# Two key projections one unit sooner, three outputs in another bank, and a norm's low part later, in an attention stage with 64 keys

## The diff under test

In the stage with 64 keys the key projections 2 and 3 are placed in units 1 and 3 (before: 2 and 4), behind the value projection; number 2 goes into bank 4, and ScalarE reads both behind the unit's exponential. The outputs placed in units 9, 14 and 15 go into bank 7 (before: 4). The second half of the low part of the next norm's chunk 0 goes from the end of unit 14 on VectorE to unit 15, right behind the subtraction there. Nothing changes in the stage with 128 keys (`own`).

```diff
-                plan(nxt, 0, (8, 8, 9, 12, 14), 9, (10, 10), (11, 13))
+                plan(nxt, 0, (8, 8, 9, 12, NU - 1), 9, (10, 10), (11, 13))
...
+            early_keys, out_low = ((), ()) if own else ((2, 3), (9, 14, 15))
...
-                elif r == 0 and more:
+                elif r == 0 and more and nh not in early_keys:
                     slots.put(u, ("kc", nh))
                 elif r == 1:
                     slots.put(u, ("v", h, 0))
+                    if h + 2 in early_keys:
+                        slots.put(u, ("kc", h + 2))
...
-                return BJ[i % 2] if own else BJ[use[0] == "out" or use == ("q", 1)]
+                if own:
+                    return BJ[i % 2]
+                return BJ[use[0] == "out" and u not in out_low or use in (("q", 1), ("kc", 2))]
...
+                    late = [use for use in uses_of[u][n_ahead:] if use[0] == "kc" and use[1] in early_keys]
                     for use in uses_of[u][n_ahead:2]:
-                        act_use(e, use)
+                        if use not in late:
+                            act_use(e, use)
                     e.wait_ge(sub_done, u + 1)
                     e.activation(t[u % 3], t[u % 3], ACT.Exp, scale=scale).then_inc(exp_done, 1)
...
-                    for use in uses_of[u][max(2, n_ahead):]:
+                    for use in late + uses_of[u][max(2, n_ahead):]:
                         act_use(e, use)
...
                                     ALU.subtract).then_inc(sub_done, 1)
+                    if u == NU - 1 and not own:
+                        for part in dve_parts.get(u, ()):
+                            dve_norm(e, *part)
                     if u >= 3 and not own:
                         dve_lo(e, u - 3)
...
-                    for part in dve_parts.get(u, ()):
+                    for part in dve_parts.get(u, ()) if own or u < NU - 1 else ():
                         dve_norm(e, *part)
```

More of the change, by code:

```diff
@@ L1370, in narrow @@
             n_uses = len(number)
-            uses_of = {u: slots.at.get(u, ()) for u in range(-1, NU + 7)}
+            uses_of = {u: slots.at.get(u, []) for u in range(-1, NU + 7)}
             def out_of(use):
```

## What the kernel has to compute

```python
def _L2_xattn_ref(hidden_states, encoder_hidden_states, mask, ...):   # H = 16 heads, HD = 16
    residual = hidden_states
    x = layer_norm(hidden_states, ln1_w, ln1_b)
    q = (x @ q_w + q_b)                        # split into heads
    k = (encoder_hidden_states @ k_w + k_b)
    v = (encoder_hidden_states @ v_w + v_b)
    scores = einsum('bhqd,bhkd->bhqk', q, k) * scale      # 64 keys per sequence
    attn = softmax(where(mask, scores, mask_value))
    out = einsum('bhqk,bhkd->bhqd', attn, v)   # heads joined again
    hidden = out @ cproj_w + cproj_b + residual
    y = gelu(layer_norm(hidden, ln2_w, ln2_b) @ fc_w + fc_b)
    return hidden + y @ proj_w + proj_b
```

## Baseline

| what | value |
|---|---|
| time, median of 3 runs | 1567.2 us (1566.74 to 1567.79) |
| the profiled execution's own time | 1566.58 us |
| its span in the profile | 1565.0 us |
| TensorE (PE) busy | 1525.1 us, 97% |
| VectorE (DVE) busy | 966.5 us, 62% |
| ScalarE (ACT) busy | 859.0 us, 55% |
| GpSimd (POOL) busy | 404.1 us, 26% |
| granted TensorE clock, mean | 0.997 |

### Profiler output for the unedited kernel

The page is one execution under the profiler, slowest core; times in us unless marked ns, Lnnn a source line. Parts: engine busy times, 40 slices in busy tenths (PEclk is TensorE's granted clock), DMA queues, the critical chain, the costliest instruction groups (busy, mean ns, idle before and its releaser), DMA issues. The chain is left out here.

```text
span 1565.0 us, 43030 instructions
## 1 busy us (share of the span) xinstructions
PE 1525.1 (97%) x18128; PEld 1350.7 (86%) x18128; DVE 966.5 (62%) x1985; ACT 859.0 (55%) x1624; POOL 404.1 (26%) x422
## 2 busy tenths in 40 slices
PE   8999999999999999999999999999999999999996
PEld 7998899888998998888988988988878888888864
DVE  7755555555587455555555676389996567865366
ACT  5544444444455444444444466577776567765476
POOL 1211011011124101101101214046763215542052
PEclk9999999999999999999999999999999999999998
DMA  5011011000011011000100000020002000000001
GB/s 207 36 35 36 1 36 35 2 35 35 2 36 35 2 35 36 28 9 35 35 2 29 28 2 28 1 83 2 5 26 82 1 28 3 29 3 28 9 20 55
DMA packets 18702, 46.04 MB, mean 29 GB/s; under 512 B 1456, under 2 KB 11712, under 8 KB 15568
## 3 DMA queue, kind: packets, MB, share of 16 engines
q1 hardware_dynamic: 14320, 39.07, 7.3%
q10 hardware_dynamic: 4192, 4.24, 0.8%
HBM read 39.11 MB, written 4.19 MB: 28 GB/s over the span
## 5 line engine op out<-in xcount | busy, mean ns | idle before, releaser
L175 PE MATMUL ps<-ch,W 128*128 128x512 f32 (+1 forms) x2592 | 597.9, 377 | 3.1 <-DVE W L243 1.3
L175 PEld LDWEIGHTS ps<-ch,W 128*128 128x128 f32 x2592 | 439.9, 188 | 84.6 <-issue 2.5
L175 PEld LDWEIGHTS ps<-W,split_arena 128*128 128x128 f32 x3084 | 392.0, 188 | 25.0 <-DVE split_arena L1094 4.5
L175 PE MATMUL ps<-W,split_arena 128*128 128x256 f32 x3084 | 406.4, 283 | 3.3 <-DVE split_arena L1094 2.5
L175 PE MATMUL ps<-W,ch 128*128 128x256 f32 x1632 | 223.8, 287 | 1.5 <-ACT arena L823 1.0
L175 PEld LDWEIGHTS ps<-W,ch 128*128 128x128 f32 x1632 | 203.8, 191 | 2.7 <-ACT arena L1562 1.4
L789 ACT ACTIVATE arena<-ps 64x256 f32<-64x256 f32 x256 | 97.0, 379 | 191.9 <-PE ps L702 188.9
L879 DVE TENSOR_REDUCE small<-ps 128x4 f32<-128x260 f32 x128 | 54.3, 424 | 209.0 <-PE ps L661 209.0
L210 POOL TENSOR_TENSOR arena<-arena 128x256 f32<-128x256 f32 x16 | 11.8, 738 | 587.0 <-PE ps L175 585.9
L839 ACT ACTIVATE arena<-ps,hbias 128x512 f32<-128x512 f32 x128 | 88.1, 688 | 121.9 <-PE ps L175 121.2
L964 DVE TENSOR_TENSOR arena<-ps,arena 128x512 f32<-128x512 f32 x128 | 88.0, 692 | 107.0 <-PE ps L175 106.7
(11 more groups left out here) (147 smaller groups left out, 1899.6 us busy)
## 6 DMA issues: line engine op xcount, KB each, us to landing
raw<-wpack SPq DMA_DIRECT2D x23, 1028.0 KB, 4.9
arena<-vb_in SPq DMA_DIRECT2D x16, 256.0 KB, 5.1
x_sb<-x_in SPq DMA_DIRECT2D x4, 512.0 KB, 8.4
arena<-ctxT SPq DMA_DIRECT2D x4, 512.0 KB, 9.3
spill<-x_sb ACTq DMA_DIRECT2D x1, 2048.0 KB, 10.8
arena<-spill ACTq DMA_DIRECT2D x1, 2048.0 KB, 9.2
arena<-ctx_tok SPq DMA_DIRECT2D x16, 128.0 KB, 2.1
out<-x_sb SPq DMA_DIRECT2D x7, 256.0 KB, 2.5
```

Source lines behind the costliest of these rows:

```text
L175: last = e.matmul(dst, lhs[a], rhs[b], start=start and n == 0, stop=stop and n == 2, skip_group_check=True)
```

## Measured

| | before | after |
|---|---|---|
| time, median of 8 runs each | 1566.86 us (1566.21 to 1568.30) | 1562.26 us (1561.96 to 1563.14) |
| the profiled execution's own time, its span | 1566.58 us, 1565.0 us | 1563.14 us, 1561.5 us |
| PE busy | 1525.1 us, 97% | 1525.8 us, 98% |

A forecast was written before the change was run, and what follows sets the result against it. The prediction took the matrix engine (PE) to set the pace in the 64-key stage. Gains of 1.9 + 0.6 + 1.0 + 0.4 = 3.9 us, less 0.3 us, gave 1563.6 us, range 1562.2 to 1565.8.

The forecast's parts named there:

- the price of sharing bank 7: Waits added in bank 7: 0.93 us for the third key projection behind the value projection, 0.3 us for outputs awaiting ScalarE.
- The start: First units, 64-key stage: moved key projections fill or remove PE stops of 2.83 us, less a new 0.93 us wait: 1.9 us.
- The output in unit 9: Output in bank 7 instead of 4: the transpose no longer waits for VectorE to empty its bank, 0.6 us gained.
- The output in unit 14: Transposes' second half still needs the low part ended at 1372.64, so they end near 1373.2, not 1374.2: 1.0 us gained.
- The norm's low part in unit 15: VectorE began its last maximum only behind this 0.96 us low part; moving it gains about 0.4 us more at the end.
- 0.3 us taken off for outputs that wait on ScalarE emptying the bank: Outputs moved to bank 7 now wait for ScalarE to empty it: 0.3 us deducted from the 3.9 us sum.
- Little given back later: PE is 97% busy and the next stage starts straight from it, so little of the gain should be lost.
- The strongest case for slower: Start's waits merely move; third key projection and three outputs wait 3.7 us against 2.0 us gained: 1568.9 us; slower chance 0.05.

## Afterwards

### Why the prediction was right in direction, and which of its steps failed

The forecast was 3.6 us off 1567.2 us, to 1563.6; measured were 4.6 us, 1566.86 to 1562.26 us, at the lower edge of its range (1562.2 to 1565.8). The main cause: TensorE sets the pace of this stage, and the change fills or removes its stops while its work stays the same. From the stage's first scores to the next norm's transposes TensorE is busy 125.27 us before and after, and the whole takes 129.16 us and not 133.39: 4.23 us of idle time went. Two parts do it and add up. With the key projections alone the stage takes 2.28 us less, with the three outputs in the projections' bank alone 1.94 us less. The third part, the norm's low part behind the last subtraction, adds nothing to them: put back alone, it leaves the stage at 129.05 us.

Two steps of the sum failed. The credit of 0.4 us for moving the norm's low part had the wrong wait: the move brought nothing. And the price of sharing bank 7 was too high: 0.93 us for the third key projection and 0.3 us for the outputs, where 0.57 us and no listed wait were measured. The second is why more was gained than forecast. The first does not show in the total, because unit 15 gained about as much by another cause, which is luck. Step by step:

- **The start, forecast 1.9 us: right in kind, 0.38 us too small.** The forecast summed TensorE's stops of 1.09, 0.93 and 0.81 us and took off a new one of 0.93 us for the third key projection behind the values' projection in one bank. That new stop measured 0.57 us, 0.36 us less. From the first scores to unit 5's scores the whole change gains 2.38 us; with the keys alone 2.28 us last to the end. Not in the sum were a new stop of 0.28 us for GpSimd and one of 0.16 us for ScalarE that moves from unit 3 to unit 5. The listed stops of before less those of after make 1.97 us of the 2.28; for the other 0.3 us no row shows a cause.
- **A bound that the start overlooked: GpSimd.** Its division of unit 1 ends 17.6 us after the first scores whatever the order of the key projections (17.61 before, 17.63 after), and the transposes in unit 3, which need it, cannot start sooner. They began at 18.04 us before and begin at 17.94 after. So arriving earlier is worth little there; what pays is getting one more projection done before that point. With the third key projection left in unit 4, TensorE waited 1.83 us for GpSimd, and unit 5's scores came at 26.86 us instead of 24.40. Of these 2.46 us, 0.99 are the projection that was no longer done ahead; 1.47 are a fall of TensorE's clock in the traced execution.
- **The output in unit 9, forecast 0.6 us: 0.76 us.** The trace of before showed 0.61 us of idle time; taking the stop away gave 0.15 us more than the idle time listed.
- **The output in unit 14, forecast 1.0 us: 0.83 us.** As forecast, only the first half of the transposes was freed; the second half waits 0.66 us for the values' low part.
- **The norm's low part in unit 15, forecast 0.4 us: failed.** The forecast read that VectorE began its last maximum only behind that low part, and credited the move with the gain of the last unit. Unit 15 did gain 0.42 us, but with the low part put back it gains 0.51 us, as with the outputs alone. The gain belongs to the output's bank: the 0.61 us that the transposes waited for VectorE to empty it are gone. What TensorE needs next from VectorE is not the maximum but the values' low part, and the norm's low part is ahead of it in both orders: the values' low part starts 91.24 us after the first scores with the whole change and 91.07 with the norm's low part back. The move of the low part on the otherwise unchanged kernel before was not run.
- **0.3 us taken off for outputs that wait on ScalarE emptying the bank: not there.** The three outputs show no such wait. In units 9 and 15 the values' matmuls run between the value projection and the output and just cover ScalarE's reading: in unit 15 it ends at 1374.48 us and the output starts at 1374.53. In unit 14 the output comes first, and the bank's last content was read a unit before.
- **Little given back later: right.** The 4.23 us are still there inside the next stage, about 130 us behind the first scores.

The strongest case for slower, that the start's stops merely move and four projections and outputs each wait 0.93 us, did not come: one of the four waits, 0.57 us.

### What to carry to other kernels

When the pacing engine has short stops, ask for each which event of another engine ends it, and whether that event moves when you arrive earlier: if not, put work of the pacing engine in front of it rather than hope to pass it. On an engine without gaps, moving a step helps only if it passes behind the instruction that someone waits for; compare the start of that instruction in both orders, not of the one next to the step. Before crediting parts of a change with their sum, run each alone: two parts here held 4.22 of 4.23 us, and the third added none.

### What the runs showed of the hardware that was not expected

With the third key projection back in unit 4, one stop of 1.83 us on TensorE, in a stage whose stops otherwise stay at 1.54 us or less, was followed about 2 us later, while TensorE worked, by a granted clock of 0.50, the 1.2 GHz level. It was back at 1.00 from 1306.5 us on, and unit 4 had lost 1.47 us: nearly as much as the stop itself. The profiles of the other kernels show 1.00 over this stage. I saw it in one traced execution. That kernel's ten runs show mean granted clocks of 0.994 to 0.996, against 0.996 to 0.997 in the nine runs on the same chip of the kernel with the second key projection in bank 7; that fits a fall in most executions, but where in them the clock fell, only the traced one shows, and that the stop caused it is not shown. The Trainium skill, "TensorE: Matmul & The Clock Gate", section "What's actually happening", names two states of this clock, an idle one at 1.2 GHz and a busy one at 2.4 GHz; the trace agrees as to the levels, 0.50 and 1.00.

GpSimd and VectorE slowed each other where they met. In all eight traces GpSimd's pair of row additions takes 1.87 or 1.88 us where it runs beside the norm's low part on VectorE in unit 14 or 15, and 1.41 to 1.44 us elsewhere in the stage; that low part takes 0.94 to 0.98 us there and 0.63 us elsewhere.
